# A fused token, scan and mixture-of-experts layer: waits, padding rows, tile loads and last choices moved, and the input projection put ahead of the features

## The edit

The wait of the second shared down product names the former round's evictions. The padding rows are issued by a function of their own, six by SyncE (four ahead of the row transposes of round 16, two behind them) and two by ScalarE. Four tile loads instead of two stand in the last round, and those of tiles 4 to 7 move from ahead of the expert stage into its first four steps. In the last two rounds, choice, place, room and table stand earlier in VectorE's program, and TensorE's rank products come after three or one gate products instead of four. In every round from 0 on, the input projection (and its tanh on ScalarE) stands ahead of the features (and their copies).

```diff
--- before.py
+++ after.py
@@ -772,6 +772,15 @@
         turns = lambda i, b: (i - b % 4) * 4 + 16
         xcount = lambda i, b: (i - b) * (32 // UNROLL) + 32
 
+        def pad_rows(eng, e):
+
+            turn = eng.value_load(roti[0:1, e:e + 1], min_val=0, max_val=P - 1)
+            row = eng.value_load(runi[0:1, e:e + 1], min_val=0, max_val=ZERO - 3 * P)
+            eng.dma_start(xs_d[bass.ds(row, 3 * P), 2 * D:XW].bitcast(I32),
+                          pads_d[e].rearrange("r q w -> (r q) w")[bass.ds(turn, 3 * P)]).then_inc(c_z, 16)
+            eng.dma_start(xs_d[bass.ds(row, 3 * P), 0:2 * D].bitcast(I32).rearrange("(i p) w -> p i w", p=P),
+                          zrow[:, 0:2 * D].bitcast(I32).rearrange("p (o w) -> p o w", o=1).broadcast_to([P, 3, D])).then_inc(c_z, 16)
+
         with nc.Block() as block:
 
             @block.sync
@@ -816,24 +825,17 @@
                     if htok(k):
                         load_unit(k - 1)
                     if isinstance(k, int) and k == NCH:
-
-
                         sp.wait_ge(c_ri, 1)
                         sp.wait_ge(c_pw, 64)
-                        for e in range(E):
-                            turn = sp.value_load(roti[0:1, e:e + 1], min_val=0, max_val=P - 1)
-                            row = sp.value_load(runi[0:1, e:e + 1], min_val=0, max_val=ZERO - 3 * P)
-                            sp.dma_start(xs_d[bass.ds(row, 3 * P), 2 * D:XW].bitcast(I32),
-                                         pads_d[e].rearrange("r q w -> (r q) w")[bass.ds(turn, 3 * P)]).then_inc(c_z, 16)
-                            sp.dma_start(xs_d[bass.ds(row, 3 * P), 0:2 * D].bitcast(I32).rearrange("(i p) w -> p i w", p=P),
-                                         zrow[:, 0:2 * D].bitcast(I32).rearrange("p (o w) -> p o w", o=1).broadcast_to([P, 3, D])).then_inc(c_z, 16)
+                        for e in range(4):
+                            pad_rows(sp, e)
                     if isinstance(k, int) and k == LAST:
 
 
                         sp.wait_ge(c_wo, 32 * NCH)
                         sp.wait_ge(c_sca, 64 * (NCH + 1))
                         sp.wait_ge(d_tb, 1)
-                        for b in range(2):
+                        for b in range(4):
                             load(b, b)
                     if has(k + 1):
                         n = k + 1
@@ -855,6 +857,9 @@
                             apart(sp, c_sps)
                             sp.dma_start_transpose(x3T[:, i].rearrange("p h k t -> p (h k) t"),
                                                    x3w[:, i, 0:2 * D]).then_inc(c_e3[i], 16)
+                    if isinstance(k, int) and k == NCH:
+                        for e in range(4, 6):
+                            pad_rows(sp, e)
                     if has(k - 1):
                         n = k - 1
                         sp.wait_ge(c_dev, (n + 1) * 2)
@@ -875,9 +880,6 @@
                             sp.dma_start(pads_d[:, r].rearrange("e q w -> q e w"), pads[:]).then_inc(c_pw, 16)
 
                 iterate(sp, body)
-                for b in range(2, UNROLL):
-                    load(b, b)
-
                 def serve(i, b):
                     sp.wait_ge(d_gl, i + 1)
                     apart(sp, d_sps)
@@ -885,9 +887,10 @@
                     apart(sp, d_sps)
                     sp.dma_start_transpose(gT2[b % 4][:].rearrange("p h k t -> p (h k) t"),
                                            gh[b % 2][:].rearrange("p h n -> p (h n)")).then_inc(d_tr[b % 4], 16)
-                    if not at_end(i + AHEAD) and not (isinstance(i, int) and i < 4):
-                        sp.wait_ge(d_ys[b % 2], halfcount(i - 4, b))
-                        apart(sp, d_sps)
+                    if not at_end(i + AHEAD):
+                        if not (isinstance(i, int) and i < 4):
+                            sp.wait_ge(d_ys[b % 2], halfcount(i - 4, b))
+                            apart(sp, d_sps)
                         load(i + AHEAD, (b + AHEAD) % UNROLL)
                     if isinstance(i, int) and i < 2 * E and i % 2:
                         u = E + i // 2
@@ -1060,7 +1063,7 @@
 
                     def shared_down(i):
                         n = k - 1
-                        at_least(pe, c_dev, n * 2 + i)
+                        at_least(pe, c_dev, n * 2)
                         t = slice(i * P, (i + 1) * P)
                         for m in range(SHM):
                             if i == 0:
@@ -1076,9 +1079,12 @@
                     if isinstance(k, int) and k == -1:
                         features(k)
                     if has(k - 1):
-                        for m in range(4):
+                        early = 1 if isinstance(k, int) and k == LAST else 3 if isinstance(k, int) and k == NCH else 4
+                        for m in range(early):
                             gate_up_shared(m)
                         ranks()
+                        for m in range(early, 4):
+                            gate_up_shared(m)
                     if has(k):
                         project(0)
                     if has(k - 1):
@@ -1089,9 +1095,7 @@
                     if has(k - 1):
                         for i in range(tiles(k - 1)):
                             shared_down(i)
-                    if htok(k + 2) and not (isinstance(k, int) and k == -1):
-                        features(k)
-                    if has(k + 1):
+                    def input_project():
                         n, w, nt = k + 1, cols(k + 1), tiles(k + 1)
                         for i in range(nt):
                             pe.wait_ge(c_e2[i], turned_rows(n, i))
@@ -1103,6 +1107,14 @@
                             last = split3(dst.rearrange("p (i t) -> p i t", t=P), lambda s_, a: win[:, s_, a, m * S:(m + 1) * S],
                                           lambda s_, b: x2T[:, 0:nt, b, s_, :], range(KD))
                         last.then_inc(c_gt, 1)
+
+                    first_win = has(k + 1) and not (isinstance(k, int) and k == -1)
+                    if first_win:
+                        input_project()
+                    if htok(k + 2) and not (isinstance(k, int) and k == -1):
+                        features(k)
+                    if has(k + 1) and not first_win:
+                        input_project()
                     if has(k):
                         n = k
                         for i in range(tiles(n)):
@@ -1238,8 +1250,14 @@
                         silu(n, 5)
                         ghigh(n, 4)
                         ghigh(n, 5)
+                    if isinstance(k, int) and k == NCH:
+                        act.wait_ge(c_ri, 1)
+                        act.wait_ge(c_pw, 64)
+                        pad_rows(act, 6)
                     if has(k):
                         rows_hi(k, 0, q)
+                    if isinstance(k, int) and k == NCH:
+                        pad_rows(act, 7)
                     if htok(k):
                         act.wait_ge(c_wi, k * 64)
                         at_least(act, c_wo, k * 32 - 32)
@@ -1255,6 +1273,16 @@
                     if htok(k):
                         A(hdn[:, 0:2, 0, :], rdn[:, 0:2, :], ACT.Copy, scale=SW)
                         A(hdn[0:HK[2], 2, 0, :], rdn[0:HK[2], 2, :], ACT.Copy, scale=SW).then_inc(c_wh, 1)
+                    def gate_tanh():
+                        n, w = k + 1, cols(k + 1)
+                        act.wait_ge(c_gt, n + 1)
+                        at_least(act, c_yf, n)
+                        A(th[:, 0:w], BG[:, 0:w], ACT.Tanh, bias=cbh[:, 0:1], scale=0.5 * SXW)
+                        A(tc[:, 0:w], BG[:, TOK:TOK + w], ACT.Tanh, bias=cb[:, 2:3], scale=SXW).then_inc(c_th, 1)
+
+                    first_win = has(k + 1) and not (isinstance(k, int) and k == -1)
+                    if first_win:
+                        gate_tanh()
                     if isinstance(k, int) and k == -1:
                         tok_out(1, 0)
                         tok_out(1, 1)
@@ -1262,12 +1290,8 @@
                         at_least(act, c_hst, (k + 1) * 16)
                         tok_out(k + 2, 0)
                         tok_out(k + 2, 1)
-                    if has(k + 1):
-                        n, w = k + 1, cols(k + 1)
-                        act.wait_ge(c_gt, n + 1)
-                        at_least(act, c_yf, n)
-                        A(th[:, 0:w], BG[:, 0:w], ACT.Tanh, bias=cbh[:, 0:1], scale=0.5 * SXW)
-                        A(tc[:, 0:w], BG[:, TOK:TOK + w], ACT.Tanh, bias=cb[:, 2:3], scale=SXW).then_inc(c_th, 1)
+                    if has(k + 1) and not first_win:
+                        gate_tanh()
                     if isinstance(k, int) and k == NCH - 1:
 
 
@@ -1417,6 +1441,15 @@
                     link(TT(pq[:, 0], pq[:, 0], pq[:, 1], ALU.add))
                     STT(pads[:, :, E], pq[:, 0, 0, :], float(T + 1), pq[:, 0, 1, :], ALU.mult, ALU.add).then_inc(c_pd, 1)
 
+                def room():
+
```

(38 more changed lines are left out.)

## The program it belongs to

```python
h = tok_kernel(x, log_dt, B_ri, inv_A_real, A_imag)         # [16, 256, 512], 2 * Re(sum_n Ct * exp(dA_log * l))
h = concat([broadcast(cls_tok), h], axis=1)                 # [16, 257, 512]

def attn(x):                                                # on layernorm(h)
    u = layernorm(x) * gamma + beta
    delta, b_proj, c_proj = split(u @ W_in + b_in, 3)       # 128 each
    alpha, tc = sigmoid(delta), tanh(c_proj)
    h_t = (1 - alpha_t) * h_{t-1} + alpha_t * b_t           # scan over the 257 tokens
    return (h_t * tc_t) @ W_out + b_out + x @ W_skip + b_skip
h = h + attn(layernorm(h))

def ffn(x):                                                 # on layernorm(h), E = 8 experts, top 2, H = 352
    scores = softmax(x @ gate_w); top 2 of 8, weights comb
    routed = sum_e comb_e * (silu(x @ w_gate_e) * (x @ w_up_e)) @ w_down_e
    shared = (silu(x @ sw_gate) * (x @ sw_up)) @ sw_down
    return routed + shared
return h + ffn(layernorm(h))
```

## Baseline

| | before |
|---|---|
| time, median of 3 | 1255.14 us (1252.26 to 1257.32) |
| the profiled execution | 1257.11 us, span 1255.4 us |
| mean granted TensorE clock | 0.931 of full speed |
| TensorE busy | 1066.7 us (85%) |
| VectorE busy | 813.4 us (65%) |
| ScalarE busy | 347.8 us (28%) |
| GpSimd busy | 383.5 us (31%) |

### Profiler output for the unedited kernel

One profiled execution on the slowest core, in us unless ns is written; L12 is line 12 of the kernel. 1 busy time (PEld: TensorE's weight loads), 2 busy tenths in 40 slices (PEclk: granted clock), 3 DMA queues, 4 the chain that ended last, 5 costly groups with the idle time before them and its releaser, 6 DMA issues.

```text
span 1255.4 us, 26490 instructions
## 1 busy us (share of the span) xinstructions
PE 1066.7 (85%) x7869; PEld 700.4 (56%) x7870; DVE 813.4 (65%) x2123; ACT 347.8 (28%) x658; POOL 383.5 (31%) x352
## 2 busy tenths in 40 slices
PE   2056798999999999999999994759899999999995
PEld 2035566657666776567665761525455555555552
DVE  7965877888888878888788663324344444444443
ACT  5312332343344333433344321101111111111110
POOL 1010220222122211221122210115455555555554
PEclk8556798999999999999999998889999999999998
DMA  7323245444544545354534589458998788778885
GB/s 249 99 44 94 68 139 133 125 143 160 155 123 134 170 137 167 98 166 151 169 102 148 164 260 351 141 109 177 191 226 137 129 136 131 128 128 134 131 131 71
DMA packets 311150, 183.57 MB, mean 146 GB/s; under 512 B 261218, under 2 KB 280034, under 8 KB 309044
## 3 DMA queue, kind: packets, MB, share of 16 engines
q1 hardware_dynamic: 294548, 137.45, 44.4%
q0 software_dynamic: 15504, 36.46, 14.4%
q10 hardware_dynamic: 1040, 8.91, 1.7%
HBM read 53.40 MB, written 79.73 MB: 106 GB/s over the span
## 4 chain that ended last, share of the span: by engine, by line
PE 60%; DVE 15%; SPq 6%; issue 4%; DMA 3%; POOLq 0%; ACT 0%; DVEq 0%; POOL 0%
PE bank L994 22%; PE bank L1144 9%; PE bank L1134 9%; PE bank L1135 9%; PE bank L1069 5%; PE bank L1008 4%; DVE wexp L1327 3%; SPq L799 2%; DVE h L1507 2%; DVE wexp L1343 2%; DVE stat L1510 1%; DVE h L1508 1%; DVE x2w L1558 1%; DMA mixed<-mixed 1%; DVE h L1520 1%
## 5 line engine op out<-in xcount | busy, mean ns | idle before, releaser
L994 PE MATMUL bank<-wexp 128*128 128x256 f16 (+2 forms) x3252 | 409.2, 287 | 7.0 <-DVE yT L1528 4.1
L994 PEld LDWEIGHTS bank<-wexp 128*128 128x128 f16 x3252 | 310.6, 99 | 86.3 <-issue 12.1
L1134 PE MATMUL bank<-wexp,rows_in 128*128 x852 | 256.4, 314 | 10.8 <-issue 3.6
L1135 PE MATMUL bank<-wexp,rows_in 128*128 x852 | 255.9, 313 | 0.0
L1069 PE MATMUL bank<-wexp 128*128 128x512 f16 x495 | 126.6, 414 | 40.5 <-DVE h L1520 40.5
L924 POOL TENSOR_TENSOR inv<-var,power 128x4 f32<-128x4 f32 x17 | 29.2, 1716 | 409.9 <-DVE var L1500 409.9
L972 POOL DMA_INDIRECT out<-x2w,rows_in x71 | 113.4, 1597 | 120.5 <-DMA out<-x2w,rows_in 83.7
L960 POOL TENSOR_TENSOR ex<-base,ld 128x8 f32<-128x8 f32 x71 | 120.1, 1692 | 84.6 <-DVE ld L1630 68.4
L1651 DVE SCALAR_TENSOR_TENSOR mixed<-bank,mixed 128x352 f32<-128x352 f32 x71 | 37.2, 525 | 165.3 <-ACT mixed L1284 115.2
L1008 PE MATMUL bank<-wexp 64*128 64x64 f32 x1024 | 72.0, 299 | 65.3 <-DVE wexp L1332 65.3
L1134 PEld LDWEIGHTS bank<-wexp,rows_in 128*128 128x128 f16 x852 | 83.3, 98 | 68.5 <-issue 28.3
(11 more groups left out here) (281 smaller groups left out, 1245.8 us busy)
## 6 DMA issues: line engine op xcount, KB each, us to landing
w_halves<-rows_in SPq DMA_DIRECT2D x16, 704.0 KB, 4.9
wexp<-w_halves ACTq DMA_DIRECT2D x1, 8704.0 KB
wexp<-w_halves SPq DMA_DIRECT2D x8, 1088.0 KB
h_tok<-tokens SPq DMA_DIRECT2D x16, 512.0 KB, 3.1
mixed<-h_tok SPq DMA_DIRECT2D x32, 256.0 KB
out<-h SPq DMA_DIRECT2D x32, 256.0 KB
w_halves<-rows_in SPq DMA_DIRECT2D x16, 384.0 KB, 5.0
x_slots<-zrow SPq DMA_DIRECT2D x8, 768.0 KB, 4.8
```

The costliest lines, as they stand in the source:

```text
L994: last = MM(dst, stat_of(step, a), mov_of(step, b), start=(s_ == 0 and a + b == 0), stop=(s_ == len(steps) - 1 and a == 1))
L1134: MM(GB[:, 0:H], xT[b][:, a, c, :], wexp[:, u, o:o + H], start=s_, stop=e_)
L1135: last = MM(UB[:, 0:H], xT[b][:, a, c, :], wexp[:, u, o + H:o + 2 * H], start=s_, stop=e_)
```

## On the chip

New time over old: 0.9528, so faster.

| | before | after |
|---|---|---|
| time, median of 4 | 1256.23 us (1252.26 to 1263.01) | 1197.53 us (1194.66 to 1200.71) |
| ratio to before | | 0.9528 (0.9479 to 0.9577) |
| span of the profiled execution | 1255.4 us | 1194.8 us |
| mean granted TensorE clock | 0.931 | 0.944 |
| TensorE busy | 1066.7 us (85%) | 1059.5 us (89%) |

The account below looks back on a forecast made before the run. TensorE was taken to set the pace in the steady rounds, its one regular stall being the second shared down product. From 1255 us, 35 for the rounds and 29 for the end were taken off: 1191 us, range 1170 to 1219.

Parts of the forecast that it names:

- The rounds: Steady rounds: without the second shared down product's stall, a net 2.3 us in each of some 15 rounds, 35 us.
- The order: Features after the input projection: later copies out of their banks may hold the next gate product by about 0.5 us.
- The clock: Every second round TensorE runs at 0.96, busy 1.2 us longer; put down to the stall, 0.6 us a round counted.
- TensorE going on 18 us sooner after the padding rows: End of rounds: choices and counts earlier, four padding pairs ahead of the row transposes; TensorE resumes about 18 us sooner.
- The table earlier: Last round: the table, taken up earlier, ends before the first loads, then 25 us after TensorE resumed; 8 us less.
- Fewer loads ahead of the first gate transpose: Four tile loads instead of eight bring the first down product forward by up to 10 us; 3 counted, second weight loads crowding.
- Together the end: End of the rounds: TensorE resuming sooner, the earlier table and fewer tile loads together save 29 us.
- the strongest way to the other side: Later features stall VectorE 3 us or more a round, ScalarE's padding pairs queue behind the weight load: about 1262 us; slower 0.03.
- VectorE as the next limit: Rounds: VectorE, at 34.5 of 40.4 us already the second limit, is stalled by the statistics by 3 us or more.

## Looking back

### Why the prediction was right in its sum, and where its steps missed

The main cause is a wait that TensorE did not need. Its second shared down product waited in every round for VectorE to evict the first one (to take its result out of its bank), though it writes another bank; that cost 40.5 us in 16 rounds of the kernel before, and the kernel after shows no idle time before that product. Taking away this wait and putting the input projection ahead of the features, and nothing else, brought the kernel from 1253.4 to 1217.0 us; the changes at the end alone brought it from 1253.1 to 1236.0 us; all together it takes 1197.5 us.

**The rounds, forecast at 35 us: 34.9, but made up otherwise.** The forecast was 2.3 us in each of some 15 rounds. The twelve regular rounds gave 22.1 us (493.1 to 471.0), 1.8 each; 12.8 us came from the start of the program, up to the rank products of round 3, which the forecast did not look at; that the two add up to 34.9 is luck. In round 1 the first chunk gives TensorE half the rows, and it comes to the features before VectorE has made their inputs. Round 1 before, in TensorE's timeline:

```profile
140.40 0.39 PE L1073 MATMUL bank<-wexp 64*128 64x512 f16 x1
146.31 7.09 PE L1008 MATMUL bank<-wexp 64*128 64x64 f32 x64 [5.53 <-DVE wexp L1332]
153.34 6.26 PE L994 MATMUL bank<-wexp 128*128 128x256 f16 x36
```

and after:

```profile
137.20 0.39 PE L1076 MATMUL bank<-wexp 64*128 64x512 f16 x1
138.34 4.09 PE L997 MATMUL bank<-wexp 128*128 128x256 f16 x36 [0.76 <-issue]
143.11 3.79 PE L1011 MATMUL bank<-wexp 64*128 64x64 f32 x64 [0.68 <-DVE wexp L1356]
```

Before, TensorE stood 5.53 us at the features until VectorE had made their inputs, and both features and projection then ran slow, 13.35 us for what after takes 7.88. With the projection first, its inputs long there, the same time is filled with work. With the new wait and the new order in rounds 0 and 1 alone the kernel took 1227.8 us, with the wait alone 1240.5.

**The order was counted as a small cost, 0.5 us a round; on top of the new wait it gave two thirds of the rounds' gain.** With the wait alone the kernel took 12.6 us less than before; the order added in rounds 0 and 1 took off another 12.7, and in all later rounds another 10.9. With the wait alone the stall moves to the features, 0.8 us in each of the twelve regular rounds, since VectorE is late with their inputs; three of those rounds then ran at clock 0.92 and took 42 us, not 39. With the order too, TensorE does the projection in that time. The cost that was forecast for it is there: 0.6 us a round for ScalarE's copies (7.0 us in twelve rounds). But the order without the new wait gained nothing (ratio 1.0116, 1.0061 to 1.0172): the long stall stays, the short one comes on top, and in the execution that was profiled nine of the twelve rounds ran at clock 0.92.

**The clock, forecast to give back 0.6 us a round: it gave nothing in the twelve rounds.** Before, seven of the twelve rounds ran at 0.96 and took some 1.2 us more than the five at 1.00. After, eight ran at 1.00 and took 38.7 to 38.8 us and four at 0.96 and took 40.2 to 40.5, although the only stall left is 0.6 us. There are fewer slow rounds, but TensorE is busy longer in rounds of either kind, and its busy time in the twelve is the same, 464.3 us before and 464.0 after. So the rounds' 22.1 us are all waiting: 27.9 us for the eviction went, and 7.0 us for the copies came. That the stall held the clock down is not borne out. The Trainium skill, TensorE: Matmul & The Clock Gate, section "The HAM clock gate", describes an activity window that runs freely, not from the kernel's start; that rounds of the same order and the same stall come out at both clocks agrees with it, but no run here separates it from other reasons. With the weight load moved later, the same four rounds are the slow ones.

**TensorE going on 18 us sooner after the padding rows: 8.0.** From the rank products of round 15 to the routing products behind the second row transpose it took 81.5 us before and 73.5 after. With choice and counts earlier, SyncE began the first pair 12.0 us sooner behind those rank products. But four pairs then held it for 29.2 us, as long as eight had before (29.0), and from the issue of the transposes to TensorE's going on it took 9.5 us instead of 5.6. The forecast put a padding pair at 3.6 us, as before. Issued earlier, the pairs met the 8.7 MB weight load that ScalarE starts at the end of round 15, and SyncE needed 27.5 us from the first transfer of the four to the transposes, 8.72 us of it at a single one. With that load moved behind them they took 12.5 us, which shows the cause; the wait for the row transposes then grew to 23.6 us, and the kernel did not get faster (ratio 0.9574, 0.9538 to 0.9611, against 0.9528, 0.9479 to 0.9577). The Trainium skill, DMA: Bandwidth & Descriptors, section "Queues, rings and completion order", says that the queues of SyncE and ScalarE have rings on the same 16 DMA engines, each of which takes turns between them; the two traces agree in that a load on ScalarE's queue slows transfers on SyncE's.

**The table earlier, forecast at 8 us: 6.5.** From TensorE's going on to the first tile load it took 25.5 us before and 19.0 after.

**Fewer loads ahead of the first gate transpose, counted at 3 us of up to 10: more.** From the first tile load to the first down product it took 27.0 us before and 20.3 after, 6.6 us less, and from there to the end 410.7 and 406.2, another 4.5. Of that last part some 3 us are clock, an estimate: before, TensorE came to the first down product out of 8.8 us of waiting and ran the 6.1 us from there at clock 0.51, after it ran there at 1.00. The rest is 1.7 us less waiting behind it (10.1 before, 8.4 after), which no run explains; with the end changed alone it was 13.4. Together the end gave 25.7 us where 29 were forecast: a term too large by 10 was nearly made up by 3.6 us more than counted at the loads and 4.5 us that stood in no term, which is luck. The parts of the end were not run apart from one another, so only their sum is shown by a run: 17.1 us with the end changed alone.

Of the strongest way to the other side, VectorE as the next limit did not come: it is busy 34.3 of 38.7 us in the new rounds, and TensorE's only regular wait is for ScalarE. Padding pairs did meet the weight load, those of SyncE above all, and that took a part of the gain at the end, not all of it.

### What to carry to other kernels

Look at what an engine does while it waits, not only at the wait: a false dependency taken away moves the stall to the next place where the other engine is late, and the gain is whole only when work that is ready stands at that place. The corrected wait gave 12.6 us alone and the new order nothing alone, and both together gave 36. Stages of two kernels must be cut at work that the change does not move: the small rank products of the last round stand behind one gate product after the change and behind four before, and a cut at them gives the last two rounds 16.1 us, where the point at which TensorE goes on behind the row transposes gives 8.0. A term of a sum that speaks of an early transfer must be priced with what else is in the queues at the new time, and not by its duration at the old one.

### What was not expected of the hardware

Short stalls can be followed by a slow stretch: with the new wait alone, behind 0.72 us of waiting the features took 5.32 us instead of 3.79 and the projection 5.83 instead of 4.10, at a granted clock of 0.92 over that round, while other rounds with 0.81 us of waiting ran on at 1.00. A transfer of 24 KB took 8.72 us of SyncE's time to issue beside an 8.7 MB load on another queue, and 0.60 us without it.
